# Constant matmuls at three steps of each middle phase of a six-layer transformer kernel

**Profiler page.** The page is one execution under the profiler, slowest core; times in us unless marked ns, Lnnn a source line. Parts: engine busy times, 40 slices in busy tenths (PEclk is TensorE's granted clock), DMA queues, the critical chain, the costliest instruction groups (busy, mean ns, idle before and its releaser), DMA issues.

```text
span 1661.7 us, 30716 instructions
## 1 busy us (share of the span) xinstructions
PE 1300.3 (78%) x10890; PEld 990.8 (60%) x10890; DVE 1276.7 (77%) x2498; ACT 962.0 (58%) x1739; POOL 437.6 (26%) x638
## 2 busy tenths in 40 slices
PE   3588788788788788788788777878868878888774
PEld 2256566666666666656656656656656666666554
DVE  6689769769769858768868957967976976976775
ACT  5366466556547557556655746655646655655641
POOL 7301421321322312302402312222132132131424
PEclk8679789789789789889979969979979978978886
DMA  3333303304303203212121230330330330320000
GB/s 80 81 66 89 66 1 68 66 1 89 68 1 67 56 12 71 50 36 51 26 59 25 65 67 5 65 66 1 88 67 1 68 66 1 88 62 1 2 29 26
DMA packets 62339, 78.93 MB, mean 47 GB/s; under 512 B 10248, under 2 KB 49176, under 8 KB 57308
## 3 DMA queue, kind: packets, MB, share of 16 engines
q1 hardware_dynamic: 62176, 76.79, 20.8%
HBM read 11.36 MB, written 2.10 MB: 8 GB/s over the span
## 4 chain that ended last, share of the span: by engine, by line
PE 48%; DVE 31%; issue 9%; ACT 7%; DMA 4%; SPq 1%; POOL 0%; DVEq 0%; ACTq 0%; POOLq 0%
DVE plo L1502 10%; PE sums L758 9%; PE s L865 6%; DVE mx L1483 6%; PE s L722 5%; PE s L741 5%; PE work L875 5%; DMA km<-xn 3%; PE sums L752 2%; ACT probs L1015 2%; DVE stats L1347 2%; PE work L823 2%; PE work L638 2%; PE work L809 2%; PE work L837 2%
## 5 line engine op out<-in xcount | busy, mean ns | idle before, releaser
L1015 ACT ACTIVATE probs<-s 128x512 f32<-128x512 f32 (+1 forms) x768 | 437.0, 575 | 379.7 <-PE s L741 368.4
L1502 DVE TENSOR_TENSOR plo<-probs 128x512 bf16<-128x512 f32 (+1 forms) x768 | 546.1, 727 | 113.5 <-ACT probs L1015 86.8
L1483 DVE TENSOR_REDUCE mx<-s 128x1 f32<-128x512 f32 (+3 forms) x600 | 346.4, 592 | 158.2 <-PE s L722 152.8
L741 PE MATMUL s<-qs,ks 128*128 128x128 f16 (+4 forms) x1584 | 314.4, 287 | 56.7 <-ACT probs L1015 36.0
L722 PE MATMUL s<-km,xq 68*128 68x128 f16 (+5 forms) x1584 | 233.3, 255 | 91.2 <-DVE mx L1483 69.4
L758 PE MATMUL sums<-probs,vbh 128*96 128x128 bf16 (+4 forms) x2208 | 290.8, 249 | 3.4 <-DVE plo L1502 2.7
L758 PE MATMUL sums<-plo,vbh 128*96 128x128 bf16 (+4 forms) x2208 | 284.2, 247 | 0.0
L722 PEld LDWEIGHTS s<-km,xq 68*128 68x128 f16 x1584 | 125.4, 119 | 200.3 <-DVE mx L1483 113.0
L758 PEld LDWEIGHTS sums<-probs,vbh 128*96 128x96 bf16 x2208 | 208.2, 137 | 45.9 <-issue 24.1
L758 PEld LDWEIGHTS sums<-plo,vbh 128*96 128x96 bf16 x2208 | 200.9, 137 | 2.3
L741 PEld LDWEIGHTS s<-qs,ks 128*128 128x128 f16 x1584 | 136.6, 106 | 102.6 <-ACT probs L1015 58.9
(11 more groups left out here) (144 smaller groups left out, 1871.1 us busy)
## 6 DMA issues: line engine op xcount, KB each, us to landing
ks<-hid SPq DMA_DIRECT2D x96, 256.0 KB, 4.2
xq<-hid SPq DMA_DIRECT2D x48, 256.0 KB, 4.1
ks<-k4lo SPq DMA_DIRECT2D x48, 256.0 KB, 3.7
qs<-q_hl SPq DMA_DIRECT2D x144, 64.0 KB, 2.9
km<-xn SPq DMA_DIRECT2D x24, 128.0 KB, 4.9
w_sb<-in_w SPq DMA_DIRECT2D x12, 256.0 KB, 3.5
rows_sb<-in_rows SPq DMA_DIRECT2D x6, 256.0 KB, 3.9
h<-in_x SPq DMA_DIRECT2D x2, 512.0 KB, 4.5
```

The lines of the kernel that those rows point to most:

```text
L741: mm = pe.matmul(dst if f == 0 else packed(dst, f, 5), ks[:, u, f, :, :].rearrange("p i j -> p (i j)"), rhs, start=True, stop=True)
L1015: act.activation(probs[:, ph.buffer(n), 0:used], s2[:, c % 2, 0:used], ACT.Exp, scale=SCALE).then_inc(S.p_ready, 1)
L1483: ins = dve.tensor_reduce(mx[:, s, g:g + k], s1[:, c % 2, at:at + k * n].rearrange("p (k n) -> p k n", n=n), AX_X, ALU.max)
L1502: dve.tensor_tensor(plo[:, ph.buffer(n), 0:used], w, high, ALU.subtract).then_inc(S.lo_ready, 1)
```

**Starting point.**

- median of 3 runs: 1664.81 us (1662.22 to 1668.24)
- profiled execution: 1663.48 us, span 1661.7 us
- mean granted TensorE clock: 0.861 of full speed
- PE busy: 1300.3 us (78%), 10890 matmuls
- DVE busy: 1276.7 us (77%)
- ACT busy: 962.0 us (58%)
- POOL busy: 437.6 us (26%)
- chain that ended last: PE 48%, DVE 31%, issue 9%, ACT 7%, DMA 4%
- L865, MLP's first matmul: 192 matmuls, 120.5 us, mean 717 ns
- L638, the transposes before it: 176, 40.4 us; idle before 69.8 us, of it 68.5 us until VectorE's xn

**Task.**

```python
L, HID, H = 6, 512, 16          # x: 2 x 1024 x 128
x = x + 0.5 * ffn(layernorm(x))
def layer(h, p):
    q, k, v = (h @ w + b for each of wq, wk, wv)        # 16 heads of 8
    scores = einsum('bhqd,bhkd->bhqk', q, k) * scale
    scores = scores * smask      # smask[i, j] = ((i & j) == 0)
    a = softmax(scores)
    att = einsum('bhqk,bhkd->bhqd', a, v)
    h = ln(h + att @ wo + bo, g1, be1)
    ff = gelu(h @ w1 + b1) @ w2 + b2
    return ln(h + ff, g2, be2)
h = scan(layer, layernorm(x))    # 6 layers
x = x + ln(h, lnf_g, lnf_b)
x = x + 0.5 * ffn(layernorm(x))
```

**Modification.** At three steps of every middle phase TensorE issues matmuls on constants: two at step 11 (the first MLP step), three at step 44 (third set, chunk 4) and one at step 46 (third set, chunk 6), each ahead of all other work of the step. One multiplies 32 columns of `mask7` with 512 columns of `mask7` (bf16) into rows 96 to 127 of `sums`, which nothing reads. They wait for nothing and signal nothing.

```diff
+FILL = (0, ..., 2, ..., 3, 0, 1, ...)    # 80 entries: 2 at index 11, 3 at 44, 1 at 46, all others 0
...
                 uses = work_uses(cur is not None, tb is not None, nxt is not None)
 
+                def keep_busy(n):
+
+                    for _ in range(n):
+                        pe.matmul(sums[96:P, 0:BANK], mask7[:, 0:32], mask7[:].unsqueeze(1).to_broadcast([P, 4, P]),
+                                  start=False, stop=True, skip_group_check=True)
+
                 def project(n, kind, g):
...
                 for i, place in enumerate(FLOW):
+                    if cur is not None and tb is not None and nxt is not None:
+                        keep_busy(FILL[i])
                     if cur is not None and place[0] in range(SETS):
                         if tb is not None and i == MLP_AT + 2 * HC:
                             pe.wait_ge(S.hid_ready, 2 * HC)
```

More of the change, by code:

```diff
@@ L141 @@
 START_0, STEPS_0 = (2, 2), 28
+FILL = (0, 0, 0, 0, 0, 0, 0, 0, 0, 0, 0, 2, 0, 0, 0, 0, 0, 0, 0, 0, 0, 0, 0, 0, 0, 0, 0, 0, 0, 0, 0, 0, 0, 0, 0, 0, 0, 0, 0, 0, 0, 0, 0, 0, 3, 0, 1, 0, 0, 0, 0, 0, 0, 0, 0, 0, 0, 0, 0, 0, 0, 0, 0, 0, 0, 0, 0, 0, 0, 0, 0, 0, 0, 0, 0, 0, 0, 0, 0, 0)
 NEGATE_LAG, TURN_LAG, ROWS_LAG = 1, 2, 3
```

**Outcome.** New time over old: 0.9829, so faster.

| | before | after |
|---|---|---|
| median | 1664.05 us (1662.22 to 1668.24, 4 runs) | 1635.88 us (1631.61 to 1637.18, 4 runs) |
| ratio | | 0.9829 (95% interval 0.9815 to 0.9844) |
| span of the profiled execution | 1661.7 us | 1635.4 us |
| mean granted TensorE clock | 0.861 | 0.891 |

The account below looks back on a forecast made before the run. The prediction took TensorE to bound the start of the MLP, with the chain of waits through its low-clock matmuls. 12 us won there less 2 us in the third set gave 10 us won: 1655 us, between 1646 and 1664 us.

Parts of the forecast that it names:

- the pair fills the gap and brings the clock up sooner: Start of the MLP: two constants fit a 0.96 us gap, clock rises 2 to 3.4 us sooner, about 12 us won.
- constants filling only 32 output columns would not bring the clock up sooner: Rival: no earlier clock, and four third-set constants cost 0.85 us a phase; 8.5 us slower, 1673 us; chance of slower 0.09.
- One reading of the prediction: Start of the MLP: the clock is already at its low level (1.2 GHz) during the first transposes of a half.
- in the third set the clock is high already: Third set: clock already high; three constants, some 0.65 us, should vanish in a 0.94 us wait for VectorE.
- The cost term: Third set: the single constant has no gap behind it, TensorE on the chain; about 0.2 us a phase, 2 us in all.
- the forecast's sum of 12 - 2 = 10 us: Ten middle phases: about 12 us won at the MLP start, less 2 us for the single constant, 10 us won.

**Why the prediction was wrong.**

It foretold 1655 us; the kernel took 1635.9 us, ratio 0.9829 (0.9815 to 0.9844).

**The main cause.** The two constants in the idle gap ahead of the first MLP matmul bring TensorE's clock from its low level (1.2 GHz) to its high one on average some 3 us sooner in the ten middle phases: 1.31 us a phase, half of the gain. The other half, 1.34 us a phase, comes at the turn between phases, where the change puts nothing: there the clock stays high longer in six of ten phases. The mean granted clock goes from 0.861 to 0.891, the time at the low level from 462 to 357 us, and TensorE is busy 24.8 us less with 60 more matmuls. The three constants in the third set are needed beside the pair: the pair alone gave 1653.6 us, the pair with the three 1638.3 us. With all six issued but the three moved behind the wait that they stood ahead of, the kernel took 1666.7 us, slower than before by 0.2%. The first half is shown by experiments. For the second they show only that the turn moves with what is changed elsewhere.

**Right: the pair fills the gap and brings the clock up sooner.** The prediction gave it 1.0 to 1.7 us a phase. The gap of 0.96 us is filled, and the clock rises 2.3 to 3.5 us past the first MLP matmul in all ten phases, where it rose 5.6 to 6.2 us past it in nine of ten; the stage is 1.31 us shorter. With the pair alone the kernel took 1653.6 us, 10 us less than before (ratio 0.9938, 0.9910 to 0.9965). With the same pair behind the wait, its gap left open, it took 1668.3 us. This agrees with the Trainium skill, "TensorE: Matmul & The Clock Gate", section "What's actually happening": "the default state is throttled, and activity releases the throttle". The rival, that constants filling only 32 output columns would not bring the clock up sooner, fell by the same numbers.

Another rival is that each phase merely lies otherwise to the clock. The traces settle it for this stage. In the 30 middle phases with the gap open and no pair (before, the four of the third set alone, four in a busy stretch) the clock rose 3.0 to 3.5 us past the first MLP matmul in the ten phases in which it had fallen 3.3 to 3.8 us ahead of it, and 5.6 to 6.4 us past it in the 20 in which it had fallen 0.7 to 1.3 or 3.9 to 4.5 us ahead. In the 40 with the pair in the gap it rose 2.3 to 3.5 us past it in every one, though in 29 it had fallen 0.7 to 1.1 or 3.9 to 4.5 us ahead, which without the pair meant the late rise.

One reading of the prediction was off, without weight for its sum: it took the clock to be low already during the transposes that it quoted. Those took 0.66 us, against 1.12 us at the low level, and the clock fell only behind them, at 725.10.

**Wrong: the step "in the third set the clock is high already".** That was read off the trace of before and taken to hold after the change; so the four constants there were booked as a cost of 2 us. With the pair alone the clock fell to the low level there in 7 of 10 phases, after two idle gaps of 0.66 to 0.94 us (for the keys' DMA) and 0.94 us (for VectorE), and in one such phase the 16 matmuls of the masked sums took 3.31 instead of 2.12 us. The first of these gaps comes with the shorter start of the MLP: before, it was at most 0.22 us in nine of ten phases, since TensorE got there later, and 0.68 us in the tenth, the one in which the clock rose early at the MLP. With the second gap filled by the three constants the clock fell in none of ten; with the three behind the wait it fell in five. Over all traces with the second gap open, it fell in 19 of the 34 phases whose first gap was 0.6 us or more, and in none of the 16 whose first gap was 0.22 us or less; with the second filled it fell in none of 25 phases whose first gap was 0.6 us or more. The cost term itself was low: 0.43 us a phase, where 0.2 was booked; it is the single constant's, as the stage with the three is no longer than before (44.48 against 44.64 us).

The four alone gave 1653.4 us, 10 us less than before. That gain is not from keeping the clock high where they stand, as it was high there before too; it came at the turn (0.96 us a phase) and at the start of the MLP (0.49 us). Four constants in a busy stretch of the same set gave 1673.8 us.

**Missing from the sum: the turn of the phases.** The prediction treated each place by itself and let the rest of the phase follow unchanged. It doesn't. The turn runs from the transpose of the last set's maxima to the first output product of the next phase; it took 20.30 us in the mean before and 18.96 us after. In the 80 middle phases of the eight traces the low clock at the turn begins either 0.9 to 3.0 us past its first transpose (49 phases, mean turn 20.5 us) or 6.6 to 7.7 us past it (31 phases, mean turn 18.3 us), and nothing lies between. Before, none of ten phases was of the late kind, after, six were. A late beginning alone doesn't make a turn short: two of the six took 21.3 us, as the clock then stayed low to the end, and two with an early beginning took 18.2 us. No kernel has a constant at the turn, and they had 0 (before), 6 (after), 3, 5, 5, 3, 6 and 3 late ones as constants were put in or moved elsewhere. The same section of "TensorE: Matmul & The Clock Gate" in the Trainium skill says that the monitor behind the clock runs free of the kernel, so that the point of the rise depends on where the work falls; the traces agree, with one and the same open gap of 0.96 us at the MLP followed, in the run with the four alone, by a rise after 5.9 us in one phase and after 3.3 us in another. Filling gaps is not what the turn needs: with the pair behind its wait the mean turn was 19.56 us, with the pair ahead of it 19.58 us.

**So the parts do not add up.** The pair alone won 10.0 us and the four alone 10.2 us, together they won 28.2 us. The pair alone leaves the clock to fall in the third set in seven phases, the four alone leave the late rise at the MLP in five; with both the clock rises early at the MLP in ten phases, stays high in the third set in ten, and into the turn in six. That the forecast's sum of 12 - 2 = 10 us is what the pair alone gives is a coincidence.

**Less low clock is not enough.** With three of the six behind their wait the profiled execution had 387 us at the low level, 75 us less than before, and took the same 1663 us. The start of the MLP was 1.22 us a phase shorter there, but the stages with the other four constants, three of them then on the path, were 1.02 and 0.64 us longer; and part of the low clock that had gone lay where TensorE waits anyway.

**What stays open.** Which phases take the short turn was seen, not foretold, and no run moved the turn by itself. It differs from one execution to the next: with the pair alone the times went from 1639.7 to 1660.7 us over ten runs, with the kernel before from 1658.9 to 1668.5 us over 54. The figures by stage and phase rest on one profiled execution of each kernel. Why all six constants hold the kernel at 1632 to 1637 us in its four runs is not shown by any single run. The single constant at step 46 seems to be of no use: without it the kernel took 1638.3 us (ratio 0.9839, 0.9809 to 0.9869), which can't be told from the change.

**What to carry to other kernels.**

A filler matmul belongs ahead of a wait, sized to the gap it fills: here it cost nothing there and raised the clock for the work behind it, while the same filler behind the wait cost its length. Time won in one stage can open a wait in the next: before counting a stage as safe because its clock is high, look at the short idle gaps in it and ask how long they will be, and whether the clock would still be high, if the stage began a microsecond earlier or later. Judge fillers together as well as one by one, over the whole phase and over several executions: here two groups worth 10 us each were worth 28 us together.

**What the runs showed of the hardware.**

- Low clock is not lost time by itself. Before, nine of ten middle phases had a low stretch between 50 and 54 us past the first MLP matmul, after none; the stage that holds it, from the first projection to the masked sums, took 23.4 us before and 23.3 after, as TensorE waited for others there.
- With the pair alone the clock fell after idle gaps of 0.78 and 0.94 us, the second 2.8 us behind the first (387.74 and 390.56). With the second one filled it fell in none of ten phases; with both open it stayed high in three of ten.
- The lengths of the phases gather at a few values: eight of the ten middle phases of before took 129.2 to 130.2 us, while after the change they mostly took by turns about 126 and 129.5 us.
- The single constant without a gap cost 0.44 us a phase, twice the 0.22 us that 512 columns take at the high level: from the first of the 16 matmuls of the masked sums to the score matmul behind them it was 2.38 us with it (777.69 to 780.07) and 1.96 us before (786.12 to 788.08).
